# Routing per pair of batches inside the attention, and expert outputs added into the result by accumulating writes

**Profile.** The page is one execution under the profiler, slowest core; times in us unless marked ns, Lnnn a source line. Parts: engine busy times, 40 slices in busy tenths (PEclk is TensorE's granted clock), DMA queues, the critical chain, the costliest instruction groups (busy, mean ns, idle before and its releaser), DMA issues. The chain is left out here.

```text
span 1429.4 us, 24216 instructions
## 1 busy us (share of the span) xinstructions
PE 1144.2 (80%) x6166; PEld 802.4 (56%) x6167; DVE 853.0 (60%) x2033; ACT 409.0 (29%) x755; POOL 620.7 (43%) x798
## 2 busy tenths in 40 slices
PE   4888416899999998278889888888379999999960
PEld 3766204566666665145555555548376777777740
DVE  2656572888888887367777777744582222222217
ACT  1434102212222221024444444442103333333310
POOL 0555431665656665235445554540003444444420
PEclk8999667999999999669999999995559999999985
DMA  5566403101110100135565555512001111111129
GB/s 163 173 216 200 133 3 87 45 23 44 44 43 23 44 0 1 61 94 139 122 146 135 111 135 136 136 41 93 25 8 48 62 62 62 62 62 62 60 60 333
DMA packets 92149, 124.96 MB, mean 87 GB/s; under 512 B 12353, under 2 KB 73666, under 8 KB 92114
## 3 DMA queue, kind: packets, MB, share of 16 engines
q1 hardware_dynamic: 68434, 78.78, 20.8%
q0 software_dynamic: 14080, 32.92, 7.0%
q10 hardware_dynamic: 9600, 12.85, 3.0%
HBM read 86.32 MB, written 37.78 MB: 87 GB/s over the span
## 5 line engine op out<-in xcount | busy, mean ns | idle before, releaser
L1195 DVE TENSOR_REDUCE c_negmax<-c_ps_s 128x2 f32<-128x512 f32 x256 | 164.5, 683 | 53.5 <-PE c_ps_s L1291 53.2
L1801 PE MATMUL e_ps_h<-w,e_xT 128*128 x576 | 185.0, 465 | 1.5 <-ACT e_xT L1721 1.5
L1163 ACT ACTIVATE c_probs<-c_ps_t 128x1024 f32<-128x1024 f32 x128 | 131.0, 1023 | 127.7 <-PE c_ps_t L1303 127.7
L896 PE MATMUL f_ps_h<-guT,b_qT 128*128 128x352 f32 x512 | 163.8, 475 | 3.8 <-ACT b_qT L743 3.7
L1695 POOL DMA_INDIRECT e_x<-x3n,e_idx x72 | 69.8, 969 | 169.9 <-DVE e_idx L1761 165.0
L1316 PE MATMUL c_ps_o<-c_probs,c_va 128*32 128x256 f32 x1024 | 121.1, 385 | 17.9 <-POOL c_probs L1090 17.9
L1801 PEld LDWEIGHTS e_ps_h<-w,e_xT 128*128 128x128 f32 x576 | 104.8, 192 | 49.1 <-issue 4.0
L896 PEld LDWEIGHTS f_ps_h<-guT,b_qT 128*128 128x128 f32 x512 | 97.7, 196 | 58.5 <-issue 10.3
L1761 DVE COPY e_idx<-token 128x1 int32 (+1 forms) x72 | 11.0, 154 | 171.7 <-PE e_ps_x L1790 171.3
L907 PE MATMUL f_ps_d<-dnT,f_hqT 128*128 128x256 f32 (+1 forms) x384 | 97.1, 395 | 19.1 <-DVE x L814 17.2
L1818 PE MATMUL e_ps_y<-w,e_gT 128*128 (+1 forms) x432 | 105.5, 380 | 1.4 <-ACT e_gT L1728 1.4
(11 more groups left out here) (282 smaller groups left out, 2157.4 us busy)
## 6 DMA issues: line engine op xcount, KB each, us to landing
o_y<-expert_out SPq DMA_DIRECT2D x32, 256.0 KB, 4.8
k_parts<-a_kp POOLq DMA_DIRECT2D x16, 384.0 KB, 3.0
c_kst<-k_parts SPq DMA_DIRECT2D x32, 192.0 KB
q_parts<-c_qp SPq DMA_DIRECT2D x16, 384.0 KB, 9.5
c_qst<-q_parts SPq DMA_DIRECT2D x32, 192.0 KB
w<-in_L_ffn_w_dram ACTq DMA_DIRECT2D x8, 704.0 KB, 5.9
a_x<-in_x_dram SPq DMA_DIRECT2D x16, 256.0 KB, 3.9
a_ctx<-in_ctx_dram SPq DMA_DIRECT2D x16, 256.0 KB, 4.7
```

The lines of the kernel that those rows point to most:

```text
L896: a = nc.tensor.matmul(ps_h[:, q, 0:HALF], qT[:, p, t, c], k.guT[:, c, q * HALF:(q + 1) * HALF], start=(c == 0), stop=(c == CH - 1))
L1163: nc.scalar.activation(probs[:, g % 4], ps_t[:].rearrange("p h (t s) -> p h t s", t=TT), ACT.Exp).then_inc(exp_done, 1)
L1195: nc.vector.tensor_reduce(negmax[:, h], ps_s[:, j].rearrange("p (t s) -> p t s", t=TT), X, ALU.max, negate=True).then_inc(max_done, 1)
L1801: m = nc.tensor.matmul(ps_h[:, p, q, 0:EF], xT[:, p, c], w1[:, bass.ds(off + (c * 2 * EF + q * EF), EF)], start=(c == 0), stop=(c == CH - 1))
```

**Starting point.**

| | us |
|---|---|
| median of three runs | 1433.52 |
| the profiled execution's own time | 1431.03 |
| its span in the trace | 1429.4 |
| PE busy in the span | 1144.2 (80%) |
| DVE busy | 853.0 (60%) |
| ACT busy | 409.0 (29%) |
| POOL busy | 620.7 (43%) |
| first and last instruction of the window attention's transposes in the trace | 591.7 and 964.1 |
| first transpose of the experts | 1071.3 |
| last scatter of the experts starts | 1383.6 |
| first read of the combine is issued | 1389.4 |

**Task.**

```python
    x = x + _L1_xattn_ref(_layernorm(x, axis=-1), ctx_1024, ctx_1024)
    x = x + _L1_ffn_ref(_layernorm(x, axis=-1), L1_ffn_router_weight, L1_ffn_w1, L1_ffn_w2)
...
        x = hidden_states.reshape(-1, h)
        logits = x @ router_weight
        probs = jax.nn.softmax(logits, axis=-1)
        _, topk_idx = jax.lax.top_k(probs, K)
        routing_map = jax.nn.one_hot(topk_idx, E, dtype=probs.dtype).sum(axis=1)
        local_probs = probs * routing_map
        y = jnp.einsum('th,ehf->tef', x, w1)
        y1, y2 = jnp.split(y, 2, axis=-1)
        g = jax.nn.silu(y1) * y2
        o = jnp.einsum('tef,efh->teh', g, w2)
        out = jnp.einsum('teh,te->th', o, local_probs)
```

**Modification.** The four stages around the experts are reduced to one. In the attention, one batch behind, the batch is normalized again (ScalarE), transposed and multiplied by the router weights; per pair of batches, VectorE finds for each token the two best experts by comparing all logits with each other, GpSimd adds up counts, TensorE turns them into ranks, and GpSimd scatters token numbers with four indirect writes per batch into a table in HBM. In the table each expert has a region of 4096 slots of its own, so a slot is known without the other batches. `x` goes to `out` and the normalized tokens and the probabilities go to `x3n` (rows of 264 instead of 256 values) in the attention too. The query's normalization moves from VectorE to ScalarE. The expert stage (71 jobs) reads each job's 128 token numbers from the table, multiplies the gate into the hidden product, and adds the result into `out` with an accumulating indirect write; each such write waits until the one before has landed. The combine is gone. At the kernel's start the table and spare rows are blanked.

```diff
-JOBS = 72
-SLOTS = JOBS * P
+JOBS = 71
+ROWS = EXPERTS * NT + EXPERTS
+WIDE = D + EXPERTS
...
+            @block.scalar
+            def _(act):
+                act.wait_ge(blanks, 2)
+                act.dma_start(table.rearrange("(q a) o -> q (a o)", q=ROWS // 4), unused[:].rearrange("q a p -> q (a p)")).then_inc(k.blanked, 16)
+                act.dma_start(x3n[B * S:B * S + P], blank[:]).then_inc(k.blanked, 16)
+                act.dma_start(out[B * S:B * S + P], blank[:, 0:D]).then_inc(k.blanked, 16)
+                act.wait_ge(k.blanked, 48)
...
+            def pool_scale(pool, n, p):
...
+            def pool_count(pool, ready, read, t0, t1):
...
+            def pool_slots(pool, j, ready, landed, t0, t1):
...
+            def pool_scatter(pool, t, ready):
+                pool.wait_ge(slots_ready, ready)
+                pool.sem_inc(taken, 1)
+                for c in range(2):
+                    pool.indirect_dma_start(table, bass.IndirectOffsetOnAxis(ap=slot[:, c, t:t + 1], axis=0),
+                                            token[:, t:t + 1], None).then_inc(scattered, 16)
...
+                        if g == 3 and earlier(n, 1):
+                            pool_scale(pool, n - 1, 1 - p)
+                        if g == 1 and p == 0 and earlier(n, 4):
+                            pool_count(pool, i - 1, i - 2, 0, 2 * TT)
+                        if p == 1 and earlier(n, 5):
+                            if g == 1:
+                                pool_slots(pool, i - 2, i - 1, (i - 2) * (4 * TT * 16), 0, 2 * TT)
+                            if g in (4, 7):
+                                pool_scatter(pool, g // 5, i - 1)
+                        if p == 0 and earlier(n, 6) and g in (4, 7):
+                            pool_scatter(pool, TT + g // 5, i - 2)
...
+            def pe_x3(pe, n, p, view):
+
+                pe.wait_ge(x3_normed, n + 1)
+                for c in range(CH):
+                    for t in range(TT):
+                        m = nc.tensor.transpose(view[:, c, t * P:(t + 1) * P], xn3[:, p, t, c * P:(c + 1) * P], k.ident[:])
+                m.then_inc(x3_turned, 1)
+
+            def pe_logits(pe, n, bank):
+                pe.wait_ge(x3T_out, n + 1)
+                for t in range(TT):
+                    for c in range(CH):
+                        m = nc.tensor.matmul(by_expert(bank)[:, t], x3T[:, c, t * P:(t + 1) * P], wr[:, c], start=(c == 0), stop=(c == CH - 1),
+                                             skip_group_check=True)
+                m.then_inc(l_done, 1)
...
                         if g == 0:
+                            if earlier(n, 2):
+                                pe_logits(pe, n - 2, ps_m[:, 0])
                             pe.wait_ge(tm_out, 2 * n + 1)
                             after(pe, o_read, n - 1)
+                            if p == 1 and earlier(n, 5):
+                                pe.wait_ge(picked_ready, i - 1)
                             pe_max(pe, n, 1)
...
+                        if g == 6 and earlier(n, 1):
+                            after(pe, o_read, n)
+                            pe.wait_ge(q_rest, min(n + LEAD + 1, B) if isinstance(n, int) else n + LEAD + 1)
+                            if not front:
+                                pe.wait_ge(max_done, HEADS * B)
+                            pe_x3(pe, n - 1, 1 - p, q_view if front else late_turn)
+                        if g == 7 and p == 0 and earlier(n, 4):
+                            pe.wait_ge(tm_out, 2 * n + 3)
+                            pe_rank(pe, i - 1, ps_m[:, 1], 0, 2 * TT)
...
-def stage_experts(nc, k, x3n, ys):
+def stage_experts(nc, k, x3n, table, out):
...
+            @block.sync
+            def _(sp):
+                for p in range(2):
+                    sp.sem_inc(listed[p], 16)
+                with sp.Fori(0, (JOBS + 1) // 2) as i:
+                    for p in range(2):
+                        n = i * 2 + p
+                        first = sp.value_load(k.job_row[0:1, bass.ds(n, 1)], min_val=0, max_val=(ROWS - 1) * P)
+                        sp.wait_ge(listed[p], i * 16 + 16)
+                        sp.sem_inc(k.seen, 1)
+                        sp.dma_start(k.tokens[:, bass.ds(n, 1)], table[bass.ds(first, P)]).then_inc(listed[p], 16)
+                for p in range(2):
+                    sp.wait_ge(listed[p], 16 * ((JOBS + 1) // 2) + 16)
...
                 def scatter(i, p, n):
 
                     pool.wait_ge(y_out, n + 1)
+                    after(pool, added, n * 16)
                     pool.sem_inc(k.taken, 1)
-                    pool.indirect_dma_start(ys, bass.IndirectOffsetOnAxis(ap=row[:, p:p + 1], axis=0), yt[:, p], None).then_inc(stored[p], 16)
+                    pool.indirect_dma_start(out, bass.IndirectOffsetOnAxis(ap=row[:, p:p + 1], axis=0), yt[:, p], None,
+                                            compute_op=ALU.add).then_inc(added, 16)
...
                 def y_evac(n, i, p):
                     dve.wait_ge(y_done, n + 1)
-                    after(dve, stored[p], i * 16)
-                    nc.vector.tensor_copy(row[:, p:p + 1], k.row[:, bass.ds(n, 1)])
+                    after(dve, added, n * 16 - 16)
+                    nc.vector.tensor_copy(row[:, p:p + 1], k.tokens[:, bass.ds(n, 1)])
                     nc.vector.tensor_copy(yt[:, p], ps_y[:, 0:D]).then_inc(y_out, 1)
...
+                def gate_of(n, p):
+
+                    e = dve.value_load(k.job_expert[0:1, bass.ds(n, 1)], min_val=0, max_val=EXPERTS - 1)
+                    dve.wait_ge(tx_done, n + 1)
+                    dve.sem_inc(gate_seen, 1)
+                    nc.vector.tensor_copy(gate[:, p:p + 1], xb[:, p, bass.ds(e + D, 1)]).then_inc(gate_ready, 1)
 
                 def step(n, i, p):
+                    dve.drain()
+                    if not isinstance(n, int) or n < JOBS - 1:
+                        gate_of(n + 1, 1 - p)
                     if not isinstance(n, int) or n < JOBS - 3:
-                        index(n + 3, 1 - p)
+                        index(n + 3, i + 1 + p, 1 - p)
                     dve.wait_ge(silu_done, n + 1)
-                    nc.vector.tensor_tensor(g[:, p], sg[:], ps_h[:, p, 1, 0:EF], ALU.mult).then_inc(g_ready, 1)
+                    nc.vector.scalar_tensor_tensor(out=g[:, p], in0=sg[:], scalar=gate[:, p:p + 1], in1=ps_h[:, p, 1, 0:EF],
+                                                   op0=ALU.mult, op1=ALU.mult).then_inc(g_ready, 1)
...
-def stage_combine(nc, k, ys, out):
```

More of the change, by code:

```diff
@@ L112, in allocators, with stage_weights @@
     return sb, psum, sem
[L115 removed]
+def stage_weights(nc, k, w, x3n, table, out):
     with ExitStack() as ctx:
@@ L935, in after, with stage_window_attention @@
         eng.wait_ge(sem, value)
[L938 to L950, removed]
+def stage_window_attention(nc, k, ctx_in, k_parts, q_parts, w1, w2, router, x3n, table, out):
     NP = 6
@@ L1003, in has, with earlier @@
             return not isinstance(n, int) or n < B
+        def earlier(n, count):
+            return not isinstance(n, int) or n >= count
         def steps(eng, step):
[L1007 to L1010, removed]
+            for n in range(7):
+                step(n, n // 2, n % 2)
+            with eng.Fori(0, (B - LEAD - 7) // 2) as i:
+                step(i * 2 + 7, i + 3, 1)
+                step(i * 2 + 8, i + 4, 0)
             for n in range(B - LEAD, B):
@@ L1174, in _ @@
                 steps(act, step)
[L1177 to L1183, removed]
+                last = B // 2 - 1
+                act_exp(act, last + 1, 0, TT)
+                act_x3(act, B - 1, last, 1)
+                act_x3_turned(act, B - 1, late_turn)
+                act_exp(act, last + 2, TT, 2 * TT)
             def dve_rest(dve, n):
@@ L1226, in dve_moments @@
                 dve.drain()
+                after(dve, x3_scaled, n)
+                dve.sem_inc(v_taken, 1)
                 for t in range(TT):
@@ new lines, in dve_compare @@
+            def dve_compare(dve, t0, t1):
+                shape = [P, t1 - t0, EXPERTS, EXPERTS]
+                dve.drain()
+                nc.vector.tensor_reduce(peak[:, t0:t1], logits[:, t0:t1], X, ALU.max)
+                other, own = (logits[:, t0:t1].unsqueeze(a).to_broadcast(shape) for a in (2, 3))
+                nc.vector.tensor_tensor(above[:, t0:t1], other, own, ALU.is_gt)
+                nc.vector.tensor_tensor(equal[:, t0:t1], other, own, ALU.is_equal)
+                dve.drain()
+                nc.vector.tensor_tensor(below[:, t0:t1], logits[:, t0:t1], peak[:, t0:t1].unsqueeze(2).to_broadcast([P, t1 - t0, EXPERTS]),
+                                        ALU.subtract).then_inc(shifted, 1)
@@ new lines, in dve_prob @@
+            def dve_prob(dve, ready, stores, t0, t1):
+                dve.wait_ge(exped, ready)
+                after(dve, p_stored, stores * 16)
+                nc.vector.tensor_reduce(total[:, t0:t1], exps[:, t0:t1], X, ALU.add)
```

(30 more changed lines are left out.)

630 lines of the change are left out of this document (289 added, 341 removed).

**Effect.** The kernel now needs 10.0% more time.

The changed kernel took 1575.51 us, the median of four runs (1565.95 to 1578.74), against 1430.88 us for the kernel before: a ratio of 1.100, interval 1.0934 to 1.1065. It is 145 us slower.

A forecast was written before the change was run, and what follows sets the result against it. The prediction took TensorE as close to setting the attention's pace and scatter landing plus 0.86 us as the experts' chain. Sum: 1433 - 73 - 38 + 40 + 21 - 4 + 3 = 1382 us, range 1340 to 1445.

The forecast's parts named there:

- experts, to the last scatter: Expert stage: 0.3 us more per job for scatter landing and gate copy, 21 us, less one job (4 us).
- blanking at the start: Kernel start: blanking was taken to add 3 us.
- GpSimd gets four table scatters of about 1 us each.: Attention: four table scatters per batch on GpSimd, which releases the value products, about 1 us each.
- the forecast of 2.5 us per batch: Attention: added transposes, logit products, waits and scatters, partly fitting into idle time, cost 2.5 us per batch, 40 us.
- 103 us go, a chain of 30 us stays.: Between attention and experts: 103 us of router, ranking and inversion go, some 30 us stay, giving back about 73 us.
- The combine goes, 38 us.: Kernel end: the combine, 36 us without matmul after 1393 us, goes; taken as 38 us saved.
- A job becomes landing plus 0.86 us, 0.3 us more.: Experts: each scatter lands before the next, chain landing plus 0.86 us; with the gate copy 0.3 us more per job.
- The way named as the strongest to a slower kernel: Experts: an accumulating scatter needs 5 us, jobs become 5.9 us, about 114 us more, kernel 1475 us; slower by over 1%: 0.12.

**Why the prediction was wrong.**

Forecast: 1382 us, faster by 51 us. Measured: 1575.5 us against 1430.9 us, slower by 145 us, a ratio of 1.100 [1.0934, 1.1065].

**The main cause.** The new scatters of token numbers into the table complete late, and the attention and the stretch behind it wait for them, directly and through transfers that complete behind them. Each scatter writes 128 numbers of 4 bytes into eight regions that lie exactly 16 KB apart. By itself such a scatter takes 7 us and eight in a row 44 us, against 14.6 us for the eight with regions 17 KB apart, and 2.4 us for one whose eight stretches lie 512 bytes apart. In the kernel, with all 64 scatters moved behind the attention the time fell from 1575.5 to 1472.0 us; with regions 17.5 KB apart and nothing else changed it fell to 1486.7 us; with 64 bytes per slot, which puts both slots and regions farther apart, and the scatters where they were, to 1441.4 us. So 134 of the 145 us are the completion time of these writes, and regions 17.5 KB apart alone give back 89 of them (79 to 99 in single runs). How much of the other 45 us belongs to the closeness of slots (4-byte rows next to each other took 8.2 us, 16 bytes apart 2.4 us) and how much to what distance still does, the runs don't part. It isn't the power of two as such: with 64-byte slots the regions lie 256 KB apart, and eight scatters took 11.3 us.

**How it reaches the engines.** In 43 us from the middle of the attention every engine works less than before, TensorE 29 us instead of 37 and GpSimd 18 instead of 22. TensorE waits 79.9 us in all for the tiny copies of the negated maxima, before 7.8 us. Issuing these copies from ScalarE's queue left 64.8 us of the wait, and the kernel took 1546 us; with GpSimd's drains replaced by semaphores it took 1553 us, and behind the attention GpSimd's stop only moved to the next use of the slots (16.6 us); both together took 1529 us. So 47 of the 145 us go through queue and drains; most of the loss comes without them. By itself, an 8 KB copy issued behind a slow scatter in the same queue landed in 7.4 us, behind a quick one in 1.7 us. TensorE's granted clock, 0.95 of full speed in the attention before, is 0.82 in the changed kernel, where it stands and waits more; its matmuls there (the second pass over the scores) grow from 276 to 308 ns. With the wait cut by 64-byte slots they take 290 ns.

**Term by term.**

| stretch | forecast, us | measured | with 64-byte slots |
|---|---|---|---|
| attention, from its first to its last output step | +40 | +171 | +76 |
| behind it, to the experts' first transpose | -73 | -20 | -66 |
| experts, to the last scatter | +17 | +31 | +29 |
| end (the combine) | -38 | -38 | -38 |
| blanking at the start | +3 | 0 | +9 |

- *"GpSimd gets four table scatters of about 1 us each."* The step that failed. The issue does take 1 us, but the sum held no term for when a scatter is complete, though the next slots, the job list and the copies behind it wait for that. (The forecast also reads TensorE as busy for 38 of 43 us; the row says 37.35, which changes nothing here.) The routing without its scatters costs 1.6 us per batch; scatters with 64-byte slots add 4.2 us (26.8 instead of 22.6 us); late completion adds 7.7 us more (34.5 us). So the forecast of 2.5 us per batch was too small even without the late completion. The 4.2 us aren't simply GpSimd's 4 us of issuing: with 64-byte slots the batches take 33.1 and 20.5 us in turn, against 24.2 and 21.0 us with no scatters between them, and each batch issues four. What holds up every second batch stays open.
- *"103 us go, a chain of 30 us stays."* The old work went, and the 30 us were right for the chain's work: 87 us stayed, but 56 of them are four stops of GpSimd behind table writes (12.0, 13.3, 11.7 and, before the first gather, 19.2 us). With 64-byte slots the same four stops are 10 us and 41 us stay; without the stops it is 30.5 and 30.6 us. The forecast had no term for these waits. That it came out so close is in part luck: it counted four table writes, and the trace has 14 issues of 1 us behind the last output step.
- *"The combine goes, 38 us."* Right: the stretch from the last scatter on shrank from 45.9 to 7.9 us.
- *"A job becomes landing plus 0.86 us, 0.3 us more."* The mechanism is right, the size was too small: the accumulating write lands in 3.8 us instead of 2.4, landing plus 0.86 us is 4.7 us, and so is the period of a job in the trace (4.69 us, instead of 4.33). Over the whole stage a job takes 4.83 instead of 4.34 us, so the experts take 31 us more, not 17.
- *The way named as the strongest to a slower kernel*, an accumulating write that needs 5 us and makes the experts 114 us longer, isn't what happened: it landed in 3.8 us, and of the 145 us at most 31 lie in the experts. What did make the kernel slower wasn't among the ways named.

The kernel with 64-byte slots, in which the scatters do complete promptly, took 1441 us, 0.7% more than the kernel before. So even without the late completion the forecast was 59 us too low, 36 of them in the attention. That number still lies in the forecast's range (1340 to 1445), but nothing was gained.

**Left open.** Why rows 4 or 8 bytes apart in regions 16 KB apart are slow. And why 64 scatters put behind the attention took at most 1.7 us each (109 us from the first issue to the first table read that waits for them all), when eight alone took 5.5 us each: the kernel's real addresses may be less regular than those of the eight, and no run tried that. Whether completion across queues is what holds the copies was seen only in the run that moved them, not isolated; and with regions 17.5 KB apart the wait for them halved while their median landing only went from 4.4 to 4.0 us.

**What to carry to other kernels.**

An indirect write has two prices, its issue and its completion, and in an overlapped stage everything that waits behind it pays the second; look up or measure the completion for the very pattern of addresses. Tables that are filled by small scattered writes are cheap to pad (a table 16 times as large cost 9 us of blanking here): try wider rows first, since 64-byte slots gave back 134 us and moving the regions from 16 to 17.5 KB gave back 89. When a stage gets slower while every engine in it gets less busy, look for the one wait that grew, and then change the transfer that completes ahead of it, not the queue.

**What the runs showed of the hardware that was not expected.**

- 128 writes of 4 bytes by one indirect transfer, awaited: rows 4 bytes apart 8.2 us, 8 bytes apart 3.8 us, 16 bytes apart and more 2.4 us. Counted to the next issue, 4 bytes at 28 bytes' distance need 2.9 us and 1 KB each 3.2 us. A plain store of 4 bytes from each partition to neighbouring places needs 8.0 us too.
- Eight stretches of 16 neighbouring rows: 2.4 us at 512 bytes from stretch to stretch, 6.9 us at 16 KB. Eight scatters with 16 rows per region in a row: 44.1 us at 16 KB (44.4 with every other row), 14.6 us at 17 KB, 11.3 us with 64 bytes per row and 256 KB from region to region, the last two with every other row.
- Other transfers land later beside such scatters: in the attention the 256 KB stores of normalized tokens landed in 12.3 us (7.4 us both with 64-byte slots and with no table writes in the attention), and the 4 KB copies in 4.4 us (2.1 and 2.5 us).
- A drain on GpSimd stood 12 to 13 us behind scatters of this kind, and 1.1 to 1.3 us behind those with 64-byte slots. With no table writes in the attention, drains there still stood 3 to 5 us.
- An accumulating indirect write of 128 rows of 1 KB: 4.6 us from issue to the next awaited issue against 3.2 us for a plain one, and 1.6 us of GpSimd against 0.96.
